# Attention heads of the first chunks in three units instead of four, and one DVE step of the second chunks moved

## The chip, the cores and the metric

The kernel runs on one core of a Trainium2 chip. The metric is the time of one execution in device microseconds (us). A core has TensorE (PE in the rows; its weight loads are PEld), VectorE (DVE), ScalarE (ACT), GpSimd (POOL) and SyncE (SP). Each works through its own list of instructions in order; they wait for each other through semaphores. PSUM has eight banks of 512 fp32 columns on 128 partitions; TensorE writes its results there.

## The reference

Two fused layers for x of shape (2, 1024, 256). Layer 0 is a memory attention beside an fp8 gated FFN. Layer 1 is a causal attention with a compressed key and value beside a mixture of low-rank experts. The change touches only the attention of layer 1:

```python
x = x + attn0(layernorm(x)) + ffn0(layernorm(x))
xn = layernorm(x)
att = einsum('bhqd,bhkd->bhqk', qf, k) * scale + causal      # H = 16 heads
att = softmax(att)
y = einsum('bhqk,bhkd->bhqd', att, v)                        # 128 per head
x = x + y.reshape(B, T, H * VD) @ wo + ffn1(xn)
```

## The kernel before

A batch entry of 1024 tokens is worked off in two chunks of 512 queries (`CH`), so there are four passes n = 0 to 3; c = n % 2. A first chunk (c = 0) sees 512 keys, which are four key blocks of 128; a second chunk (c = 1) sees 1024 keys, eight blocks. Each pass runs layer 0, then the experts of layer 1, then the queries, then the 16 heads of the attention.

The engines go through the heads by lists of steps, one step per head h, each cut into units (before: one key block j). Heads 0 and 1 and the last two are written out, the ones between run in a loop of two heads per turn. In a step, TensorE makes the rough scores of head h+1 (`rough_scores`, L1373 and the mask L1376, banks 0 and 1 in turn), the scores of head h with the keys on the partitions (`scores`, L1386 to L1388, three bf16 products for one fp32 product), then subtracts each query's maximum (`less_max`: mask L1396, L1398), and three units later multiplies the weights with the values (`values`, L1413 to L1416). A score of unit j lies in bank 2 + j % 4.

VectorE finds the row maxima of head h+1 (`row_max`, L983); GpSimd spreads them on a diagonal (`diagonal_max`, L345), which `less_max` of head h+1 multiplies in. ScalarE takes the exponential twice (`exps`, L559 into PH in bf16, L560 in place), VectorE subtracts the two (`p_low`, L996), which gives the low part PL. In a first chunk key block j has only the queries from j on: 512, 384, 256 and 128 columns.

When a head's values are done, ScalarE copies the context out of its bank (`copy_context`, L568; bank 6 for even heads, 7 for odd ones), VectorE inverts the sum (`invert`, L1001) and GpSimd multiplies (`context`, L355). After each pair of heads TensorE turns the result (`turn_context`, L1425, four fp32 transposes into bank 7), ScalarE makes its high part (`context_high`, L572) and VectorE its low part (`context_low`, L1007). Bank 7 is also the context bank of the odd heads, so the first `values` of an odd head waits for `context_low` (semaphore `ctl_ready`). For the last pair bank 3 is used.

Of the kernel before, what the change touches and what calls it, by code (L numbers as in the profile page):

```python
# [5 lines left out]
B, T, D = 2, 1024, 256  # L6
# [28 lines left out]
def fused_two_layers(nc, x_in, const_in, wq0_in, wo0_in, mem_in, mnorm_in, mrow_in, bw_in, bwself_in,  # L35
# [6 lines left out]
    with ctx:  # L42
# [104 lines left out]
        PH = cut.take(RING * CH // 2, bf16).rearrange("p (b n) -> p b n", b=RING)  # L147
        PL = cut.take(RING * CH // 2, bf16).rearrange("p (b n) -> p b n", b=RING)
# [92 lines left out]
        def score_bank(j):  # L241
            return 2 + j % RING
# [55 lines left out]
        def _(pool):  # L298
# [11 lines left out]
            for n in range(B * NC):  # L310
# [22 lines left out]
                def diagonal_max(h, par):  # L333
# [7 lines left out]
                    if not (isinstance(h, int) and h < 2):  # L341
                        pool.wait_ge(S["st_ready"], jn(h, 0) - NJ)
                    elif n and isinstance(h, int):
                        pool.wait_ge(S["st_ready"], jn(0, 0))
# [47 lines left out]
        def _(act):  # L392
# [93 lines left out]
            def layer1(n):  # L486
# [65 lines left out]
                def exps(h, j):  # L552

                    w0 = max(0, j - TPC * c) * 128
                    i, p = jn(h, j), j % RING
                    act.wait_ge(S["st_ready"], i + 1)
                    if not (isinstance(h, int) and h == 0 and j < RING):
                        act.wait_ge(S["pv_done"], i - RING + 1)
                    nc.scalar.activation(PH[:, p, w0:CH], ps[:, score_bank(j), w0:CH], ACT.Exp)  # L559
                    nc.scalar.activation(ps[:, score_bank(j), w0:CH], ps[:, score_bank(j), w0:CH], ACT.Exp) \  # L560
                        .then_inc(S["ph_ready"], 1)

                def copy_context(h, par):

                    act.wait_ge(S["pv_done"], jn(h, NJ - 1) + 1)
# [4 lines left out]
                def context_high(pair, bank=7):  # L570
# [3 lines left out]
                                   ps[:, bank, :]).then_inc(S["cth_ready"], 1)  # L574
# [11 lines left out]
                with act.Fori(1, H // 2 - 1) as hp:  # L586
                    step(hp * 2, 0, pair=hp - 1 if c else None)
                    step(hp * 2 + 1, 1, pair=None if c else hp - 1)
                step(H - 2, 0, pair=H // 2 - 2 if c else None)
                step(H - 1, 1, pair=None if c else H // 2 - 2)  # L590
                copy_context(H - 1, 1)
                context_high(H // 2 - 1, 3)
# [10 lines left out]
        def _(dve):  # L603
# [247 lines left out]
            def layer1(n):  # L851
# [140 lines left out]
                def p_low(h, j):  # L992
                    w0 = max(0, j - TPC * c) * 128
                    p = j % RING
                    dve.wait_ge(S["ph_ready"], jn(h, j) + 1)
                    v.tensor_tensor(PL[:, p, w0:CH], ps[:, score_bank(j), w0:CH], PH[:, p, w0:CH], ALU.subtract) \  # L996
# [6 lines left out]
                def context_low(pair, bank=7):  # L1003
# [3 lines left out]
                    v.tensor_tensor(at(QTL), ps[:, bank, :], at(QTH), ALU.subtract).then_inc(S["ctl_ready"], 1)  # L1007

                def step(h, par, pair=None, first=False, last=False):

                    for j in range(NJ):
                        if not last:
                            for u in units(j):
                                row_max(h + 1, 1 - par, u)
                        if c and not last and j == NJ - 2:
                            join_max(h + 1, 1 - par)
                        if j >= 1:
                            p_low(h, j - 1)
                        elif not first:
                            p_low(h - 1, NJ - 1)  # L1020
# [5 lines left out]
                        if first and n + 1 < B * NC and j == 0:  # L1026
                            dve.wait_ge(x_loaded[(n + 1) % NC], ((n + 1) // NC) * 16 + 16)
                            row_stats(n + 1, 0)
                        if last and n + 1 < B * NC and j == ROWS_SLOT[c]:
# [15 lines left out]
                with dve.Fori(1, H // 2 - 1) as hp:  # L1045
                    step(hp * 2, 0, pair=hp - 1 if c else None)
                    step(hp * 2 + 1, 1, pair=None if c else hp - 1)
                step(H - 2, 0, pair=H // 2 - 2 if c else None)
                step(H - 1, 1, pair=None if c else H // 2 - 2, last=True)
                p_low(H - 1, NJ - 1)  # L1050
                invert(H - 1)
                context_low(H // 2 - 1, 3)
# [11 lines left out]
        def _(pe):  # L1064
# [170 lines left out]
            def layer1(n):  # L1235
# [143 lines left out]
                def scores(h, j):  # L1379

                    t0 = max(0, j - TPC * c)
                    if isinstance(h, int) and h == 0 and j < 2:
                        pe.wait_ge(S["qtl_ready"], n * 16 + 15 + j)
                    dst, key = ps[:, score_bank(j), t0 * 128:CH], slice(j * 128, j * 128 + 128)
                    qh, ql = query(QTH, h, t0, TPC), query(QTL, h, t0, TPC)
                    mm(dst, KTH[:, key], qh, start=True, stop=False)  # L1386
                    mm(dst, KTH[:, key], ql, start=False, stop=False)  # L1387
                    mm(dst, KTL[:, key], qh, start=False, stop=False)  # L1388

                def less_max(h, par, j):  # L1390

                    t0 = max(0, j - TPC * c)
                    if j == 0:
                        pe.wait_ge(S["maxd_ready"], n * H + h + 1)
                    if j >= TPC * c:
                        mm(ps[:, score_bank(j), t0 * 128:t0 * 128 + 128], maskb[:, :], identb[:, :],  # L1396
                           start=False, stop=False)
                    mm(ps[:, score_bank(j), t0 * 128:CH], onesb[:, :],  # L1398
                       maxd[:, par, t0:TPC, :].rearrange("p t c -> p (t c)"), start=False, stop=True) \
                        .then_inc(S["st_ready"], 1)  # L1400

                def values(h, par, j, turned=None):

                    if j == 0 and not (isinstance(h, int) and h < 2):
                        pe.wait_ge(S["cv_ready"], n * H + h - 1)
                    if j == 0 and turned is not None:
                        pe.wait_ge(S["ctl_ready"], n * (H // 2) + turned)
                    pe.wait_ge(S["pl_ready"], jn(h, j) + 1)


                    for t in range(max(0, j - TPC * c), TPC):
                        dst, tok = context_bank(par)[:, t, :], slice(t * 128, t * 128 + 128)
                        mm(dst[:, 0:65], PH[:, j % RING, tok], LAT[:, j, 0:65],  # L1413
                           start=j == 0 and t == 0, stop=False)
                        mm(dst[:, 0:64], PH[:, j % RING, tok], LAT[:, j, 65:129], start=False, stop=False)  # L1415
                        last = mm(dst[:, 0:65], PL[:, j % RING, tok], LAT[:, j, 0:65], start=False,  # L1416
# [153 lines left out]
```

## Time and profile before

| what | value |
|---|---|
| three runs | 1102.34, 1103.07, 1104.30 us, median 1103.07 |
| profiled execution | 1102.96 us, its span 1101.0 us |
| busy share of the span | PE 87%, PEld 56%, DVE 75%, ACT 52%, POOL 15% |
| chain that ended last | PE 62%, DVE 19%, issue 7%, ACT 7%, ACTq 3%, POOL 1% |
| mean granted TensorE clock | 0.955 of full speed |
| heads of the first chunks | about 198 to 278 us and 708 to 789 us |
| heads of the second chunks | about 412 to 577 us and 924 to 1089 us |

The first chunks' heads take some 80 us each, the second chunks' some 165 us each. The busy shares are means over stages with quite different limits; the two kinds of heads have to be read each by itself.

### The profile page before, as it was taken

The numbers are of one execution on the slowest core, as the hardware profiler recorded it, in microseconds if no ns is written. First come the engines' busy times: TensorE is split into PE (matmuls) and PEld (weight loads), VectorE is DVE, ScalarE is ACT, GpSimd is POOL, SyncE is SP. The second block draws the span as 40 slices with busy tenths as digits, with TensorE's granted clock in tenths as the row PEclk, the third lists the DMA queues.
The fourth block names the chain that finished last, engine by engine and source line by source line (L and its number), as shares of the span: only waits on it lengthen the run. The fifth ranks groups of instructions, "written<-read, shape, count | busy, mean of one in ns | idle before, by whom it ended". The sixth has DMA issues, their size and how long they took to land.

```text
span 1101.0 us, 24387 instructions
## 1 busy us (share of the span) xinstructions
PE 960.8 (87%) x8854; PEld 621.2 (56%) x8974; DVE 826.7 (75%) x1755; ACT 572.3 (52%) x1173; POOL 169.9 (15%) x217
## 2 busy tenths in 40 slices
PE   2858799889878989999999799898897998999998
PEld 1724464666444646666664546466555554666666
DVE  0778749877676599888877676977677679888884
ACT  0343225667432247777774333566551345777774
POOL 0000003332000131111110002332200022111110
PEclk9568899999999999999999899999998999999999
DMA  9700000000001000000000000000000000000000
GB/s 356 231 0 1 1 1 1 1 0 1 1 0 39 1 1 2 1 0 0 0 2 1 30 10 1 1 1 0 1 1 19 1 1 1 2 0 0 0 1 20
DMA packets 12434, 20.14 MB, mean 18 GB/s; under 512 B 1692, under 2 KB 10764, under 8 KB 11860
## 3 DMA queue, kind: packets, MB, share of 16 engines
q1 hardware_dynamic: 6976, 11.94, 3.1%
q10 hardware_dynamic: 5396, 7.35, 1.9%
q8 instruction: 42, 0.69, 0.3%
q14 instruction: 20, 0.16, 0.1%
HBM read 17.19 MB, written 2.10 MB: 18 GB/s over the span
## 4 chain that ended last, share of the span: by engine, by line
PE 62%; DVE 19%; issue 7%; ACT 7%; ACTq 3%; POOL 1%; DVEq 0%; POOLq 0%; another core or an unknown queue 0%
PE ps L1387 6%; PE ps L1118 5%; PE ps L1373 5%; PE ps L1398 5%; PE ps L1119 5%; PE ps L1388 5%; PE ps L1120 5%; PE ps L1386 4%; PE ps L1413 3%; PE ps L1415 3%; PE ps L1416 3%; ACTq L394 2%; DVE arena L948 2%; PE ps L1174 2%; PE ps L1160 2%
## 5 line engine op out<-in xcount | busy, mean ns | idle before, releaser
L559 ACT ACTIVATE arena<-ps 128x512 bf16<-128x512 f32 (+3 forms) x384 | 188.9, 492 | 124.1 <-PE ps L1398 115.7
L983 DVE TENSOR_REDUCE pm<-ps 128x1 f32<-128x512 f32 (+3 forms) x384 | 207.3, 551 | 42.4 <-PE ps L1376 28.2
L996 DVE TENSOR_TENSOR arena<-ps,arena 128x512 bf16<-128x512 f32 (+3 forms) x384 | 208.8, 553 | 25.0 <-ACT ps L560 19.0
L560 ACT ACTIVATE ps<-ps 128x512 f32<-128x512 f32 (+3 forms) x384 | 188.0, 490 | 0.0
L1413 PE MATMUL ps<-LAT,arena 128*128 128x65 bf16 x1152 | 144.2, 193 | 17.8 <-ACT arena L568 6.2
L1415 PE MATMUL ps<-LAT,arena 128*128 128x64 bf16 x1152 | 145.1, 195 | 0.0
L1416 PE MATMUL ps<-LAT,arena 128*128 128x65 bf16 x1152 | 143.3, 192 | 0.0
L1387 PE MATMUL ps<-arena,KTH 128*128 (+4 forms) x384 | 125.6, 327 | 3.2
L1413 PEld LDWEIGHTS ps<-LAT,arena 128*128 128x128 bf16 x1152 | 109.1, 96 | 33.7 <-ACT arena L568 10.9
L1398 PE MATMUL ps<-maxd,onesb 128*128 128x512 bf16 (+3 forms) x382 | 124.8, 327 | 2.6 <-POOL maxd L345 2.6
L1388 PE MATMUL ps<-arena,KTL 128*128 (+4 forms) x384 | 125.6, 327 | 0.0
L1415 PEld LDWEIGHTS ps<-LAT,arena 128*128 128x128 bf16 x1152 | 108.1, 97 | 26.4
L1373 PE MATMUL ps<-KTH,arena 128*128 128x512 bf16 (+3 forms) x356 | 112.3, 322 | 7.3 <-DVE pm L983 4.6
L1416 PEld LDWEIGHTS ps<-LAT,arena 128*128 128x128 bf16 x1152 | 109.0, 99 | 0.0
L1386 PE MATMUL ps<-arena,KTH 128*128 (+4 forms) x322 | 102.0, 317 | 0.7 <-DVE arena L961 0.4
L323 POOL TENSOR_TENSOR arena<-arena,const 128x256 f32<-128x256 f32 x64 | 48.5, 758 | 207.8 <-ACT arena L529 205.6
L529 ACT COPY arena<-ps 128x512 f32<-128x512 f32 x64 | 37.5, 585 | 66.5 <-PE ps L1120 66.5
L355 POOL TENSOR_TENSOR arena<-arena,linv 128x256 f32<-128x256 f32 x64 | 39.2, 613 | 192.7 <-DVE linv L1001 192.7
L1396 PE MATMUL ps<-identb,maskb 128*128 128x128 bf16 x256 | 56.4, 220 | 0.4
L1339 PE MATMUL ps<-const,arena 128*128 128x128 f32 x256 | 41.7, 285 | 16.7 <-DVE arena L955 16.5
L1376 PE MATMUL ps<-maskb,identb 128*128 128x128 bf16 x256 | 55.1, 219 | 0.0
L1398 PEld LDWEIGHTS ps<-maxd,onesb 128*128 128x128 bf16 x384 | 37.5, 98 | 30.1 <-POOL maxd L345 6.2
(225 smaller groups left out, 2059.4 us busy)
## 6 DMA issues: line engine op xcount, KB each, us to landing
arena<-wo_dram ACTq DMA_DIRECT2D x1, 2048.0 KB, 3.9
xg<-x_dram SPq DMA_DIRECT2D x4, 512.0 KB, 8.1
arena<-wqT_dram ACTq DMA_DIRECT2D x1, 2048.0 KB, 15.6
arena<-wg_dram SPq DMA_DIRECT2D x1, 2048.0 KB, 17.9
out_dram<-xg SPq DMA_DIRECT2D x4, 512.0 KB, 2.9
arena<-wgu_dram SPq DMA_DIRECT2D x1, 1376.0 KB
const<-const_dram SPq DMA_DIRECT2D x1, 1216.0 KB, 10.1
arena<-wqr_dram ACTq DMA_DIRECT2D x1, 1024.0 KB, 19.4
```

The lines of the kernel that those rows point to most:

```text
L559: nc.scalar.activation(PH[:, p, w0:CH], ps[:, score_bank(j), w0:CH], ACT.Exp)
L560: nc.scalar.activation(ps[:, score_bank(j), w0:CH], ps[:, score_bank(j), w0:CH], ACT.Exp) \
L983: v.tensor_reduce(pm[:, par, j:j + 1], ps[:, bank, 0:w], AX.X, ALU.max, negate=True) \
L996: v.tensor_tensor(PL[:, p, w0:CH], ps[:, score_bank(j), w0:CH], PH[:, p, w0:CH], ALU.subtract) \
L1373: last = mm(ps[:, bank, 0:w], query(QTH, h, t, t + 1), KTH[:, half * 512:half * 512 + w], start=True, stop=half < c)
L1386: mm(dst, KTH[:, key], qh, start=True, stop=False)
L1387: mm(dst, KTH[:, key], ql, start=False, stop=False)
L1388: mm(dst, KTL[:, key], qh, start=False, stop=False)
L1398: mm(ps[:, score_bank(j), t0 * 128:CH], onesb[:, :], maxd[:, par, t0:TPC, :].rearrange("p t c -> p (t c)"), start=False, stop=True) \
L1413: mm(dst[:, 0:65], PH[:, j % RING, tok], LAT[:, j, 0:65], start=j == 0 and t == 0, stop=False)
L1415: mm(dst[:, 0:64], PH[:, j % RING, tok], LAT[:, j, 65:129], start=False, stop=False)
L1416: last = mm(dst[:, 0:65], PL[:, j % RING, tok], LAT[:, j, 0:65], start=False, stop=j == NJ - 1 and t == TPC - 1)
```

## The change

First chunks (c = 0): key blocks 1 and 3 become one unit. Block 1 takes columns 128 to 511 of a bank and block 3 columns 0 to 127, so a head has three units of 512, 512 and 256 columns in place of four of 512, 384, 256 and 128. Three score banks (2, 4 and 5) hold them, and six weight buffers in place of four (three per head, for two heads). As the lag of `values` stays at three units, a head's values now all run in the next head's step. The turned context gets bank 3 to itself (bank 2 for the last pair), and the turn moves from the second unit of an odd step to the first unit of the next even step. `copy_context` moves to the end of a step, `invert` to the first unit of the step after. `scores` waits for the low part of the head before in the same unit (`pl_ready`), as it overwrites its bank. The mask's product moves from `less_max` to `scores`, ahead of the wait for the diagonal. Heads 2 and 3 are written out ahead of the loop.

Second chunks (c = 1): `context_low` moves from the last unit of an even step to the second unit of the odd step behind it. Its bank stays 7.

```diff
+        UNITS = ((((0, 0, 0),), ((1, 1, 128), (3, 3, 0)), ((2, 2, 256),)),
+                 tuple(((j, max(0, j - TPC), max(0, j - TPC) * 128),) for j in range(2 * TPC)))
...
-        def score_bank(j):
-            return 2 + j % RING
+        def score_bank(c, u):
+            return 2 + u % RING if c else (2, 4, 5)[u]
+        def weight_buffer(c, par, u):
+            return u % RING if c else 3 * par + u
+        def turned_bank(c, pair):
+            final = isinstance(pair, int) and pair == H // 2 - 1
+            return (3 if final else 7) if c else (2 if final else 3)
...
                 def step(h, par, pair=None, first=False):                 # ScalarE
-                    for j in range(NJ):
-                        if j == 3 and not first:
+                    for u in range(NU):
+                        if c and u == 3 and not first:
                             copy_context(h - 1, 1 - par)
-                        if pair is not None and j == (7 if c else 2):
+                        if pair is not None and u == (7 if c else 1):
                             context_high(pair)
-                        exps(h, j)
+                        exps(h, par, u)
+                    if not c and not first:
+                        copy_context(h - 1, 1 - par)
...
                 def step(h, par, pair=None, first=False, last=False):     # VectorE
...
-                        if j == 3 and not first:
+                        if c and u == 3 and not first:
                             invert(h - 1)
-                        if pair is not None and j == (7 if c else 2):
+                        if not c and u == 0 and not (isinstance(h, int) and h < 2):
+                            invert(h - 2)
+                        if pair is not None and u == (1 if c else 2):
                             context_low(pair)
...
-                with dve.Fori(1, H // 2 - 1) as hp:
-                    step(hp * 2, 0, pair=hp - 1 if c else None)
-                    step(hp * 2 + 1, 1, pair=None if c else hp - 1)
+                with dve.Fori(1 if c else 2, H // 2 - 1) as hp:
+                    step(hp * 2, 0, pair=None if c else hp - 2)
+                    step(hp * 2 + 1, 1, pair=hp - 1 if c else None)
...
+                def scores(h, u):                                         # TensorE
+                    if isinstance(h, int) and h == 0:
+                        if u < 2:
+                            pe.wait_ge(S["qtl_ready"], n * 16 + 15 + u)
+                    elif not c:
+                        pe.wait_ge(S["pl_ready"], unit_number(b, c, h, u) - NU + 1)
+                    for k, (j, t0, at) in enumerate(UNITS[c][u]):
...
+                        if j >= TPC * c:
+                            mm(dst[:, 0:128], maskb[:, :], identb[:, :], start=False, stop=False)
...
-                        if pair is not None and j == (6 if c else 1):
+                        if pair is not None and u == (6 if c else 0):
                             turn_context(pair)
...
+                with pe.Fori(1 if c else 2, H // 2 - 1) as hp:
+                    step(hp * 2, 0, pair=hp - 1 if c else hp - 2)
+                    step(hp * 2 + 1, 1, turned=hp)
+                step(H - 2, 0, pair=H // 2 - 2 if c else H // 2 - 3)
+                step(H - 1, 1, turned=H // 2 - 1, last=True)
+                if not c:
+                    turn_context(H // 2 - 2)
+                for u in range(NU - LAG, NU):
+                    values(H - 1, 1, u)
```

TensorE's list in the loop of the first chunks, before, at the end of the odd step: the scores of key block 3, then the first values of the odd head itself.

```order
L1386 REGISTER_ALU
L1386 MATMUL ps<-arena,KTH 128x128
L1387 ISA
L1387 MATMUL ps<-arena,KTH 128x128
L1388 MATMUL ps<-arena,KTL 128x128
L1396 MATMUL ps<-identb,maskb 128x128
L1398 MATMUL ps<-maxd,onesb 128x128
L1413 MATMUL ps<-LAT,arena 128x65 [waits pl_ready,ctl_ready,cv_ready]
L1415 MATMUL ps<-LAT,arena 128x64
```

The same list now, in the second unit of the odd step (L1425 to L1429 are the scores and their mask, L1436 `less_max`, L1454 `values`): key block 3 stands behind block 1.

```order
L1427 MATMUL ps<-arena,KTL 128x384
L1429 MATMUL ps<-identb,maskb 128x128
L1425 REGISTER_ALU
L1425 MATMUL ps<-arena,KTH 128x128
L1426 ISA
L1426 MATMUL ps<-arena,KTH 128x128
L1427 MATMUL ps<-arena,KTL 128x128
L1429 MATMUL ps<-identb,maskb 128x128
L1436 MATMUL ps<-maxd,onesb 128x384
L1436 MATMUL ps<-maxd,onesb 128x128
L1447 REGISTER_ALU
L1454 MATMUL ps<-LAT,arena 128x65 [waits pl_ready]
```

The values there belong to the head before, and the wait for `ctl_ready` is gone from `values`; in the first chunks it is left only at the turn itself.

VectorE's list in the loop of the second chunks, before, from the end of the even step (the last two low parts, then `context_low`) into the odd step's row maxima.

```order
L996 TENSOR_TENSOR arena<-ps,arena 128x384 [waits ph_ready]
L995 REGISTER_ALU
L996 TENSOR_TENSOR arena<-ps,arena 128x256 [waits ph_ready]
L1004 REGISTER_ALU
L1007 ISA [waits cth_ready]
L1007 REGISTER_ALU
L1007 TENSOR_TENSOR arena<-ps,arena 128x512
L981 ISA
L983 TENSOR_REDUCE pm<-ps 128x1 [waits rough_ready]
L981 REGISTER_ALU
L983 TENSOR_REDUCE pm<-ps 128x1 [waits rough_ready]
```

The same list now, in the odd step (L1008 is `row_max`, L1022 `p_low`, L1033 `context_low`).

```order
L1006 REGISTER_ALU
L1008 TENSOR_REDUCE pm<-ps 128x1 [waits rough_ready]
L1021 REGISTER_ALU
L1022 TENSOR_TENSOR arena<-ps,arena 128x128 [waits ph_ready]
L1006 REGISTER_ALU
L1008 TENSOR_REDUCE pm<-ps 128x1 [waits rough_ready]
L1021 REGISTER_ALU
L1022 TENSOR_TENSOR arena<-ps,arena 128x512 [waits ph_ready]
L1030 REGISTER_ALU
L1033 ISA [waits cth_ready]
L1033 REGISTER_ALU
L1033 TENSOR_TENSOR arena<-ps,arena 128x512
```

`context_low` stands behind three row maxima and two low parts that it stood ahead of.

## Rows read from the trace of the kernel before

**Rows 1.** Busy us by stretch (PE, PEld, DVE, ACT, POOL), granted clock, DMA share, GB/s.

```profile
197.00:276.00 79.00, 70.47 (x898) 51.21 (x911) 61.22 (x156) 54.77 (x149) 25.21 (x31) 0.99 0.00 1
412.00:577.00 165.00, 158.98 (x2000) 107.55 (x2032) 143.29 (x299) 124.91 (x279) 26.85 (x34) 1.00 0.00 1
```

**Rows 2.** Timeline, first chunk, one step of TensorE: start, us, engine, line, operation [idle].

```profile
227.23 0.38 PE L1398 MATMUL ps<-maxd,onesb 128*128 128x512 bf16 x1
...
228.83 0.38 PE L1373 MATMUL ps<-KTH,arena 128*128 128x512 bf16 x1
...
229.69 0.22 PE L1386 MATMUL ps<-arena,KTH 128*128 x1
...
229.96 0.19 PE L1413 MATMUL ps<-LAT,arena 128*128 128x65 bf16 x1
...
230.33 0.22 PE L1373 MATMUL ps<-KTH,arena 128*128 128x128 bf16 x1
...
231.39 0.10 PEld L1396 LDWEIGHTS ps<-identb,maskb 128*128 128x128 bf16 x1 [0.47 <-POOL maxd L345]
```

**Rows 3.** Timeline, first chunk, TensorE at the end of an odd step.

```profile
726.28 0.20 PE L1413 MATMUL ps<-LAT,arena 128*128 128x65 bf16 x1 [0.98 <-DVE arena L1007]
```

**Rows 4.** Timeline, first chunk: the turn, and the way from row maximum to diagonal.

```profile
228.85 0.69 DVE L996 TENSOR_TENSOR arena<-ps,arena 128x512 bf16<-128x512 f32 x1
...
230.29 1.04 POOL L345 TENSOR_TENSOR maxd<-identb,pm 128x512 bf16<-128x512 bf16 x1 [3.77 <-DVE pm L983]
...
233.06 0.63 PE L1425 MATMUL ps<-const,arena 128*128 128x128 f32 x4
233.52 0.38 PE L1373 MATMUL ps<-KTH,arena 128*128 128x512 bf16 x1
...
234.00 0.69 DVE L983 TENSOR_REDUCE pm<-ps 128x1 f32<-128x512 f32 x1 [0.24 <-PE ps L1376]
...
234.85 1.04 POOL L345 TENSOR_TENSOR maxd<-identb,pm 128x512 bf16<-128x512 bf16 x1 [2.94 <-PE ps L1398]
```

**Rows 5.** Timeline, ScalarE: first exponential of heads 1 and 15, both first chunks.

```profile
202.80 0.60 ACT L559 ACTIVATE arena<-ps 128x512 bf16<-128x512 f32 x1 [1.34 <-PE ps L1398]
...
272.84 0.60 ACT L559 ACTIVATE arena<-ps 128x512 bf16<-128x512 f32 x1 [0.61 <-PE ps L1398]
...
714.03 0.60 ACT L559 ACTIVATE arena<-ps 128x512 bf16<-128x512 f32 x1 [2.65 <-PE ps L1398]
...
783.76 0.60 ACT L559 ACTIVATE arena<-ps 128x512 bf16<-128x512 f32 x1 [0.61 <-PE ps L1398]
```

**Rows 6.** Timeline, VectorE at the end of the first chunk's last head.

```profile
276.32 0.68 DVE L1007 TENSOR_TENSOR arena<-ps,arena 128x512 bf16<-128x512 f32 x1
276.92 0.42 DVE L996 TENSOR_TENSOR arena<-ps,arena 128x256 bf16<-128x256 f32 x1
```

**Rows 7.** Timeline, second chunks, TensorE: values and the rough scores behind them.

```profile
443.24 0.39 PE L1373 MATMUL ps<-KTH,arena 128*128 128x512 bf16 x1 [0.67 <-DVE pm L983]
...
452.84 0.19 PE L1413 MATMUL ps<-LAT,arena 128*128 128x65 bf16 x1
...
453.12 0.38 PE L1373 MATMUL ps<-KTH,arena 128*128 128x512 bf16 x1
...
463.18 0.19 PE L1413 MATMUL ps<-LAT,arena 128*128 128x65 bf16 x1
...
464.05 0.39 PE L1373 MATMUL ps<-KTH,arena 128*128 128x512 bf16 x1 [0.43 <-DVE pm L983]
...
954.76 0.39 PE L1373 MATMUL ps<-KTH,arena 128*128 128x512 bf16 x1 [0.30 <-DVE pm L983]
```

**Rows 8.** Timeline, second chunk, VectorE around the low part of the context.

```profile
462.62 0.69 DVE L1007 TENSOR_TENSOR arena<-ps,arena 128x512 f32 x1 [0.69 <-ACT arena L572]
...
465.08 0.68 DVE L996 TENSOR_TENSOR arena<-ps,arena 128x512 bf16<-128x512 f32 x1
...
466.53 0.69 DVE L996 TENSOR_TENSOR arena<-ps,arena 128x512 bf16<-128x512 f32 x1 [0.42 <-ACT ps L560]
```

More of the change, by code:

```diff
@@ L1001, in invert, with context_low @@
                     v.reciprocal(linv[:, :], cv[:, :, 64]).then_inc(S["linv_ready"], 1)
-                def context_low(pair, bank=7):
+                def context_low(pair):
                     dve.wait_ge(S["cth_ready"], n * (H // 2) + pair + 1)
@@ L1044, in layer1 @@
                 step(1, 1)
-                with dve.Fori(1, H // 2 - 1) as hp:
[L1046 to L1050, printed above, removed]
+                if not c:
+                    step(2, 0)
+                    step(3, 1)
+                with dve.Fori(1 if c else 2, H // 2 - 1) as hp:
+                    step(hp * 2, 0, pair=None if c else hp - 2)
+                    step(hp * 2 + 1, 1, pair=hp - 1 if c else None)
+                step(H - 2, 0, pair=None if c else H // 2 - 3)
+                step(H - 1, 1, pair=H // 2 - 2 if c else None, last=True)
+                p_low(H - 1, 1, NU - 1)
+                if not c:
+                    invert(H - 2)
+                    context_low(H // 2 - 2)
                 invert(H - 1)
-                context_low(H // 2 - 1, 3)
+                context_low(H // 2 - 1)
             layer0(0, None)
@@ new lines, in less_max @@
+                def less_max(h, par, u):
+                    if u == 0:
+                        pe.wait_ge(S["maxd_ready"], n * H + h + 1)
+                    for k, (j, t0, at) in enumerate(UNITS[c][u]):
+                        last = mm(ps[:, score_bank(c, u), at:at + (TPC - t0) * 128], onesb[:, :],
+                                  maxd[:, par, t0:TPC, :].rearrange("p t c -> p (t c)"), start=False,
+                                  stop=k == len(UNITS[c][u]) - 1)
+                    last.then_inc(S["st_ready"], 1)
@@ L1405, in values @@
+                def values(h, par, u, turned=None):
+                    if u == 0 and not (isinstance(h, int) and h < 2):
                         pe.wait_ge(S["cv_ready"], n * H + h - 1)
[L1406 removed]
+                    if c and u == 0 and turned is not None:
                         pe.wait_ge(S["ctl_ready"], n * (H // 2) + turned)
[L1408 to L1416, printed above, removed]
[L1417 removed]
+                    pe.wait_ge(S["pl_ready"], unit_number(b, c, h, u) + 1)
+                    p = weight_buffer(c, par, u)
+                    for k, (j, t0, at) in enumerate(UNITS[c][u]):
+                        for t in range(t0, TPC):
+                            dst, tok = context_bank(par)[:, t, :], slice(at + (t - t0) * 128, at + (t - t0) * 128 + 128)
+                            mm(dst[:, 0:65], PH[:, p, tok], LAT[:, j, 0:65], start=u == 0 and t == 0, stop=False)
+                            mm(dst[:, 0:64], PH[:, p, tok], LAT[:, j, 65:129], start=False, stop=False)
+                            last = mm(dst[:, 0:65], PL[:, p, tok], LAT[:, j, 0:65], start=False,
+                                      stop=u == NU - 1 and t == TPC - 1)
```

140 lines of the change are left out of this document (67 added, 73 removed).

## The prediction

> **What bounds the kernel now.** I read the busy time by stretch first, then the timeline of one head in each kind of chunk, engine by engine, and followed back every idle time of TensorE to what ended it.
>
> In the first chunk's heads TensorE is busy 70.47 of 79 us, VectorE 61.22, ScalarE 54.77, GpSimd 25.21, at a granted clock of 0.99 [rows 1]. No engine is full, so waits set the time. There are two of them. At the end of each odd step TensorE idles 0.98 us until `context_low` has freed bank 7 [rows 3]; this row is one of twelve, six in each first chunk, of 0.98 or 1.03 us. And ahead of `less_max` it idles 0.47 us until GpSimd has made the diagonal [rows 2].
>
> In the second chunk's heads TensorE is busy 158.98 of 165 us [rows 1]. The one wait that comes again in its loop stands in the odd steps: the rough scores wait for a row maximum, 0.43 us in a typical row of the first such chunk, 0.67 us in its first loop turn, 0.30 us in the other second chunk [rows 7]. VectorE is late there because it stood 0.69 us idle for ScalarE's high part, ahead of `context_low` [rows 8].
>
> **First chunks: the new round of one head.** A head's round goes from the `less_max` of its first unit to that of the next head. Two things run in it: TensorE's own list, and the way of the maximum (last rough scores, row maximum, diagonal, `less_max`), which starts in the middle of that list.
>
> The list from `less_max` to the last rough scores (512 wide): before, 228.83 - 227.23 = 1.60 us [rows 2], with 15 products of values in it (9 of key block 1, 6 of block 2). Key block 3's scores, mask and `less_max` come into it: 229.96 - 229.69 = 0.27. So do 9 more products of values, since the first two units now carry 12 each: 12 products take 230.33 - 229.96 = 0.37, so 9 take 0.28 [rows 2]. New: 1.60 + 0.27 + 0.28 = 2.15 us.
>
> The way of the maximum, from those rough scores on: 234.00 - 233.52 = 0.48 until VectorE starts, 0.69 the maximum, 234.85 - 234.69 = 0.16 until GpSimd starts, 1.04 the diagonal [rows 4], and from its end, 230.29 + 1.04 = 231.33, to TensorE at 231.39 another 0.06 [rows 2, 4]. Sum 2.43 us. TensorE's own work in the same time: before, 231.39 - 228.83 = 2.56, wait included; block 3 (0.27) and 12 values (0.37) leave it, 3 values (0.09) and the mask of the first unit (0.05, as block 3's 0.27 is five products of 128 columns) come in: at most 2.06. So TensorE stands and waits at least 0.37 us, and the maximum's way sets the round: 2.15 + 2.43 = 4.58 us.
>
> The turn (233.52 - 233.06 = 0.46 us, [rows 4]) now lies between `less_max` and the last rough scores of even steps, so it lengthens those rounds to 5.04. The wait for `context_low` goes: bank 3 is rewritten only a pair later, and `context_high` and `context_low` find their input ready.
>
> From the first exponential of head 1 to that of head 15 are 14 rounds, 6 of them with a turn (steps 4 to 14; the last pair but one is turned behind the last step): 14 x 4.58 + 6 x 0.46 = 66.9 us. Before: 272.84 - 202.80 = 70.0 and 783.76 - 714.03 = 69.7 [rows 5]. Gain 3.1 + 2.8 = 5.9 us. Even rounds gain nothing from the merged unit; the plain ones even grow a little, since the list ahead of the last rough scores is longer. It is the odd rounds' bank wait that pays.
>
> The end of the chunk hangs on VectorE's list: there `context_low` stood ahead of the last low parts and the reciprocal (276.92 - 276.32 = 0.60 us), and now comes behind; the merged unit's low part is 128 columns wider, (0.69 - 0.42) / 2 = 0.13 [rows 4, 6]. Gain 0.47, in two chunks 0.9.
>
> What I cost at nothing here. ScalarE loses two instructions a head and VectorE one; neither sets the round, so that gives nothing. The new wait of `scores` for `pl_ready` has the rest of the step queued behind it, and then ScalarE and everything after. In the first unit the low part is ready 228.85 + 0.69 - 227.23 = 2.3 us after `less_max` [rows 2, 4], and is wanted about 4.58 - 0.7 = 3.9 us after it (0.7 for the thirteen times 128 columns of scores and mask ahead of the next `less_max`). In the third unit VectorE has, from the end of the row maximum, a low part, in even steps `context_low`, two row maxima and the low part itself to do, some 0.6 us each or less, and is done about 4.2 us after the last rough scores; it is wanted at about 4.58 + 0.3. So 0.7 to 1.6 us cover that wait; if VectorE slipped by more, the excess would come onto the round once a head. `copy_context` at the end of ScalarE's step and `invert` a step later have a whole step before the next copy. Two more heads of written-out code per chunk lie where steps of the same length were written out already. For all this together I take 0, with bounds of -1 and +3 us (0.1 us a head on 28 rounds, about the 0.06 to 0.16 us of one handing-over in the way of the maximum).
>
> **Second chunks.** Without the wait, values to rough scores take 453.12 - 452.84 = 0.28 us; with it, 464.05 - 463.18 = 0.87, so 0.59 is lost where the row says 0.43 idle (the end of a matmul is modelled, which hides 0.16) [rows 7]. So 0.67 idle means 0.83 lost, and 0.30 means 0.46. There are six loop turns in each second chunk: 0.83 + 5 x 0.59 = 3.8 and 6 x 0.46 = 2.8. With `context_low` two units later, ScalarE has long made the high part, and VectorE goes on to the row maxima at once. What is late next: `context_low` then pushes the following row maximum and low part by 0.6 us. Right behind, VectorE idled 0.42 us for an exponential [rows 8], which takes up most of it, and TensorE needs those row maxima two units later, more than 1 us on. The first `values` of the odd head, which wait for `ctl_ready`, stand another two units behind. Gain 6.5 us; bounds 0 (VectorE's push comes out again at the diagonal of the next head) and 6.5.
>
> **The sum** against the profiled execution's 1102.96 us: 5.9 + 0.9 + 6.5 = 13.3 us, so 1089.7 us. That execution lies 0.1 us below the median of the runs, which is less than the rounding here.
>
> **The rivals.**
> (a) The first chunks gain nothing. The new rounds average 66.9 / 14 = 4.78 us against 5.00 before, so 0.22 us more on each would eat the gain. For it: three handings-over stand in the way of the maximum, and a longer list. Against: each piece is read from a row. Time: 1102.96 - 6.5 = 1096.5.
> (b) The second chunks gain nothing, as above: VectorE is busy 143.29 of 165 us there [rows 1], so a push of 0.6 us might live on until the diagonal. Against: the 0.42 us idle next to it. Time: 1102.96 - 6.8 = 1096.2.
> (c) The way of the maximum is shorter than I put it and TensorE's own list bounds the first chunks: 2.15 + 2.06 = 4.2 us a head, 28 x 0.37 = 10 us less: about 1079.
> (d) Slower: TensorE's clock falls to its lower level in the first chunks, since it now stops once in every head, with three banks to go round. Its list of 4.2 us would take 8.4, so 3.8 us more per head; from 13.3 / 3.8 = 3.5 such heads on, of 32, the kernel is slower, and a whole chunk of 16 would give 1089.7 + 61 = about 1150. Against: the clock is 0.99 before, with a stop of about 1 us in every pair and 0.47 us in others [rows 1 to 3], and the stops get shorter. The Trainium skill (TensorE: Matmul & The Clock Gate, "A second HAM failure mode: psum-queue depth-cycling") tells of a kernel that cycled through PSUM banks with small idles between its groups of matmuls and whose clock swung between the two levels. By that rule this case would be (d); the trace of before, which has such stops and keeps its clock, does not agree with it.
> (e) The change does what it says, but other stages shift against it, and nothing measurable is left.
>
> **How the numbers follow.** Forecast 0.73, (a) 0.09, (b) 0.08, (c) 0.04, (d) 0.03, (e) 0.03. A measurement can tell 0.2%, which is 2.2 us, so all of the forecast, (a), (b) and (c) count as faster; some of (a) and (e) may come with more loss than I put. Faster 0.93, within 0.2% 0.03, slower 0.04. The forecast's own bounds are 1088.7 and 1092.7; (a) and (b) end at 1096.5. On the low side I allow a third of (c). Range 1085.5 to 1096.
>
> **What would show it.** In the profile after: the idle of TensorE that names `context_low` is gone from the first chunks; the first exponentials of following heads lie 4.6 us apart, 5.0 where a turn lies between; ahead of each first `less_max` TensorE waits 0.4 to 0.5 us for GpSimd; no wait for the low part stands ahead of `scores`. In the second chunks VectorE no longer idles for the high part, and the rough scores of the odd steps start 0.28 us behind the values; a pair is shorter by 0.46 to 0.59 us. I am wrong if the rounds are 4.8 us or longer, if they are near 4.2 us, or if the wait in the second chunks comes back at another line.

## The result, and the profile after

Four executions of the changed kernel took 1086.93 to 1089.18 us, median 1087.67; the kernel before, run beside it, 1102.34 to 1108.12 us, median 1103.68. The ratio is 0.985, with a 95% interval of 0.9824 to 0.9875. The forecast was 1089.7 us, 13.3 us less than before; the medians lie 16.0 us apart, so the kernel became faster as forecast and by some 2 us more. The profiled execution took 1087.90 us, 15.06 us less than the profiled one of before.

Two lines of the page after: the busy time of each engine in its span of 1086.1 us, and the chain that ended last.

```profile
PE 965.8 (89%) x8974; PEld 618.3 (57%) x8974; DVE 820.6 (76%) x1723; ACT 568.5 (52%) x1109; POOL 170.8 (16%) x217
...
PE 65%; DVE 19%; ACT 5%; issue 5%; ACTq 3%; POOL 2%; POOLq 0%; DVEq 0%
```

TensorE's share rises from 87% to 89%, and "issue" in the chain falls from 7% to 5%. The same by stretch, after (columns as in [rows 1]): heads of the first and of the second first chunk, then of both second chunks.

```profile
197.00:276.00 79.00, 73.74 (x946) 52.59 (x945) 61.14 (x146) 53.63 (x119) 26.22 (x33) 1.00 0.00 1
409.00:570.00 161.00, 159.78 (x2035) 107.40 (x2034) 142.00 (x297) 124.97 (x279) 26.83 (x33) 1.00 0.00 1
706.00:778.00 72.00, 69.34 (x908) 49.77 (x907) 55.00 (x128) 50.50 (x112) 23.65 (x29) 1.00 0.00 1
912.00:1072.00 160.00, 159.88 (x2036) 107.67 (x2037) 140.41 (x284) 124.89 (x279) 25.11 (x32) 1.00 0.00 1
```

In the 79 us of [rows 1] TensorE is now busy 73.74 us where it was 70.47, and in the second chunks it hardly stops. The clock stays at its upper level in all four.

One head of the first chunk, after, in the timeline of all the engines that the way of the maximum passes; it answers to [rows 2] and [rows 4].

```profile
221.74 0.39 PE L1436 MATMUL ps<-maxd,onesb 128*128 128x512 bf16 x1
...
223.90 0.38 PE L1407 MATMUL ps<-KTH,arena 128*128 128x512 bf16 x1
...
224.38 0.69 DVE L1008 TENSOR_REDUCE pm<-ps 128x1 f32<-128x512 f32 x1 [0.32 <-PE ps L1410]
...
225.23 1.04 POOL L361 TENSOR_TENSOR maxd<-identb,pm 128x512 bf16<-128x512 bf16 x1 [1.93 <-DVE pm L1008]
...
226.33 0.10 PEld L1436 LDWEIGHTS ps<-maxd,onesb 128*128 128x128 bf16 x1 [0.35 <-POOL maxd L361]
...
226.93 0.63 PE L1465 MATMUL ps<-const,arena 128*128 128x128 f32 x4
...
231.39 0.39 PE L1436 MATMUL ps<-maxd,onesb 128*128 128x512 bf16 x1
```

From `less_max` (L1436) to the last rough scores (L1407, 512 wide) it is 2.16 us, and from there to the next `less_max` 2.43 us: 0.48 to VectorE, 0.69 the maximum, 0.16 to GpSimd, 1.04 the diagonal, 0.06 to TensorE. The round takes 4.59 us, the next one, with the turn (L1465) in it, 5.06. Ahead of that `less_max` (its weight load is shown) TensorE waits 0.35 us for the diagonal. The wait for `context_low` of [rows 3] is gone. The waits of the weight loads, 205 to 265 us, after (us in total, times, longest):

```profile
PEld ps L1436 <- POOL maxd L361: 5.1, 13, 0.5
PEld ps L1407 <- issue: 2.5, 10, 0.3
```

Every head waits for the diagonal. The other line are rough scores that wait for a bank to be read; they stand behind the last wide rough scores, so they run beside the way of the maximum and cost nothing.

ScalarE's marks of the first chunks after, in answer to [rows 5]: the first exponential of heads 0, 1 and 15 and the last copy of a context.

```profile
197.87 0.60 ACT L578 ACTIVATE arena<-ps 128x512 bf16<-128x512 f32 x1 [0.98 <-PE ps L1436]
...
203.39 0.60 ACT L578 ACTIVATE arena<-ps 128x512 bf16<-128x512 f32 x1 [2.45 <-PE ps L1436]
...
270.35 0.60 ACT L578 ACTIVATE arena<-ps 128x512 bf16<-128x512 f32 x1 [0.84 <-PE ps L1436]
...
275.31 0.38 ACT L586 COPY arena<-ps 128x260 f32<-128x260 f32 x1 [1.16 <-POOL arena L371]
...
702.21 0.60 ACT L578 ACTIVATE arena<-ps 128x512 bf16<-128x512 f32 x1 [1.76 <-PE ps L1436]
...
706.96 0.60 ACT L578 ACTIVATE arena<-ps 128x512 bf16<-128x512 f32 x1 [1.79 <-PE ps L1436]
...
773.90 0.60 ACT L578 ACTIVATE arena<-ps 128x512 bf16<-128x512 f32 x1 [0.84 <-PE ps L1436]
...
778.86 0.38 ACT L586 COPY arena<-ps 128x260 f32<-128x260 f32 x1 [1.16 <-POOL arena L371]
```

The second chunks after: TensorE's values and the rough scores behind them, and VectorE around the low part of the context, in answer to [rows 7] and [rows 8].

```profile
438.57 0.19 PE L1454 MATMUL ps<-LAT,arena 128*128 128x65 bf16 x1
...
438.85 0.38 PE L1407 MATMUL ps<-KTH,arena 128*128 128x512 bf16 x1
...
440.57 0.68 DVE L1033 TENSOR_TENSOR arena<-ps,arena 128x512 f32 x1
...
441.50 0.68 DVE L1022 TENSOR_TENSOR arena<-ps,arena 128x512 bf16<-128x512 f32 x1
```

Rough scores follow the values after 0.28 us, and VectorE stands idle neither ahead of `context_low` (L1033) nor of the low part behind it: the push has eaten the 0.42 us of [rows 8].

From such marks (starts of ScalarE's rows) comes the whole account, in us:

| stretch | before | after | gain | predicted |
|---|---|---|---|---|
| 1st first chunk, head 0 to head 1 | 4.69 | 5.52 | -0.83 | 0 |
| head 1 to head 15 | 70.04 | 66.96 | 3.08 | 3.1 |
| head 15 to the last copy | 5.43 | 4.96 | 0.47 | 0.47 |
| 2nd first chunk, head 0 to head 1 | 5.58 | 4.75 | 0.83 | 0 |
| head 1 to head 15 | 69.73 | 66.94 | 2.79 | 2.8 |
| head 15 to the last copy | 5.43 | 4.96 | 0.47 | 0.47 |
| 1st second chunk, first exponential to last copy | 163.15 | 159.36 | 3.79 | 3.8 |
| 2nd second chunk, the same | 161.38 | 158.57 | 2.81 | 2.8 |
| all else in the execution | | | 1.65 | 0 |

The heads gave 13.41 us where 13.3 was forecast. That the heads come out so near is in part chance: the two terms of 0.83 us, which the forecast does not have, cancel. Of the 1.65 us of all else, 1.23 lie at one place, the end of the second first chunk: from the last copy to `context_high` it was 792.45 - 789.19 = 3.26 us before and is 780.89 - 778.86 = 2.03 after. The other 0.42 are for the most part what is left of gains of 0.2, 0.6 and 0.6 us and a loss of 1.1 us in the stages outside the heads, which no part of the change touches. The transposes in the timeline of before:

```profile
788.03 0.19 PE L1413 MATMUL ps<-LAT,arena 128*128 128x65 bf16 x1 [1.81 <-issue]
...
789.62 1.94 PE L1128 MATMUL ps<-const,arena 128*128 128x128 f32 x8 [0.51 <-ACT arena L568]
791.35 1.06 PE L1425 MATMUL ps<-const,arena 128*128 128x128 f32 x4
```

The stretches of the transposes in the two first chunks of before, with the granted clock as the last column but two:

```profile
789.60:792.40 2.80, 2.78 (x12) 2.39 (x12) 0.18 (x1) 0.00 (x0) 0.61 (x1) 0.52 0.00 0
278.60:280.40 1.80, 1.56 (x12) 1.27 (x12) 0.18 (x1) 0.15 (x2) 0.61 (x1) 1.00 0.00 0
```

And the timeline after:

```profile
777.65 0.20 PE L1454 MATMUL ps<-LAT,arena 128*128 128x65 bf16 x1 [0.56 <-DVE arena L1022]
...
779.29 1.09 PE L1162 MATMUL ps<-const,arena 128*128 128x128 f32 x8 [0.91 <-ACT arena L586]
780.22 0.63 PE L1465 MATMUL ps<-const,arena 128*128 128x128 f32 x4
```

Before, TensorE stopped for 1.81 us ahead of the last values, and the transposes then ran at 0.52 of full speed, nearly all of it the lower of the clock's two levels; after, it stops for 0.56 and 0.91 us and the transposes run at full speed.

### The profile page after: what moved, and what is told of

It is laid out like the page before. It is cut to its first block, busy times and chain, and to the rows that moved or that the text cites. A ratio compares the mean times of both kernels' runs of the same rounds, so it can differ in the third digit from the quotient of the medians.

```text
span 1086.1 us, 24390 instructions
## 1 busy us (share of the span) xinstructions
PE 965.8 (89%) x8974; PEld 618.3 (57%) x8974; DVE 820.6 (76%) x1723; ACT 568.5 (52%) x1109; POOL 170.8 (16%) x217
## 4 chain that ended last, share of the span: by engine, by line
PE 65%; DVE 19%; ACT 5%; issue 5%; ACTq 3%; POOL 2%; POOLq 0%; DVEq 0%
PE ps L1436 6%; PE ps L1152 6%; PE ps L1407 5%; PE ps L1425 5%; PE ps L1426 5%; PE ps L1427 5%; PE ps L1154 5%; PE ps L1153 5%; PE ps L1455 3%; PE ps L1454 3%; PE ps L1456 3%; ACTq L410 3%; DVE arena L973 2%; PE ps L1208 2%; PE ps L1194 2%
## 5 line engine op out<-in xcount | busy, mean ns | idle before, releaser
L1008 DVE TENSOR_REDUCE pm<-ps 128x1 f32<-128x512 f32 (+3 forms) x384 | 206.5, 551 | 52.9 <-PE ps L1410 29.9
L578 ACT ACTIVATE arena<-ps 128x512 bf16<-128x512 f32 (+1 forms) x352 | 183.3, 521 | 115.8 <-PE ps L1436 109.9
L1022 DVE TENSOR_TENSOR arena<-ps,arena 128x512 bf16<-128x512 f32 (+1 forms) x352 | 204.2, 588 | 16.3 <-ACT ps L579 14.1
L579 ACT ACTIVATE ps<-ps 128x512 f32<-128x512 f32 (+1 forms) x352 | 181.8, 517 | 0.0
L1454 PE MATMUL ps<-LAT,arena 128*128 128x65 bf16 x1152 | 141.2, 193 | 1.9 <-DVE arena L1022 1.9
L1455 PE MATMUL ps<-LAT,arena 128*128 128x64 bf16 x1152 | 142.0, 195 | 0.0
L1456 PE MATMUL ps<-LAT,arena 128*128 128x65 bf16 x1152 | 140.4, 191 | 0.0
L1425 PE MATMUL ps<-arena,KTH 128*128 (+4 forms) x384 | 125.3, 326 | 0.5 <-DVE arena L986 0.2
L1426 PE MATMUL ps<-arena,KTH 128*128 (+4 forms) x384 | 125.3, 326 | 0.0
L1436 PE MATMUL ps<-maxd,onesb 128*128 128x512 bf16 (+3 forms) x384 | 120.4, 327 | 5.3 <-POOL maxd L361 4.3
L1407 PE MATMUL ps<-KTH,arena 128*128 128x512 bf16 (+3 forms) x384 | 120.2, 326 | 4.2 <-DVE pm L1008 2.5
L1454 PEld LDWEIGHTS ps<-LAT,arena 128*128 128x128 bf16 x1152 | 109.0, 96 | 19.0 <-DVE arena L1022 2.2
L1436 PEld LDWEIGHTS ps<-maxd,onesb 128*128 128x128 bf16 x384 | 36.2, 98 | 39.1 <-POOL maxd L361 18.8
L1429 PE MATMUL ps<-identb,maskb 128*128 128x128 bf16 x256 | 56.1, 219 | 0.0
```

The lines of the kernel that those rows point to most:

```text
L578: nc.scalar.activation(PH[:, p, cols], s, ACT.Exp)
L579: nc.scalar.activation(s, s, ACT.Exp).then_inc(S["ph_ready"], 1)
L1008: v.tensor_reduce(pm[:, par, j:j + 1], ps[:, bank, 0:w], AX.X, ALU.max, negate=True) \
L1022: v.tensor_tensor(PL[:, p, cols], ps[:, score_bank(c, u), cols], PH[:, p, cols], ALU.subtract) \
L1407: last = mm(ps[:, bank, 0:w], query(QTH, h, t, t + 1), KTH[:, half * 512:half * 512 + w], start=True, stop=half < c)
L1425: mm(dst, KTH[:, key], qh, start=k == 0, stop=False)
```

## The experiments

The kernel before, run beside them, had a median of 1103.48 us with the first four and of 1103.10 us with the last two.

**The second chunks undone.** Theory: the two parts of the change are independent, and the second is worth 6.5 us.

```diff
-                        if pair is not None and u == (1 if c else 2):
+                        if pair is not None and u == (7 if c else 2):
                             context_low(pair)
...
-                    step(hp * 2, 0, pair=None if c else hp - 2)
-                    step(hp * 2 + 1, 1, pair=hp - 1 if c else None)
+                    step(hp * 2, 0, pair=hp - 1 if c else hp - 2)
+                    step(hp * 2 + 1, 1)
... (the last two heads likewise)
```

> The changed kernel with the second chunks' low part of the context back in the last unit of the even step, so that only the first chunks are changed. Theory (the wait of VectorE for the high part is what the second chunks lost, 0.59 us a pair in one and 0.46 us in the other): 6.5 to 7 us slower than the changed kernel, about 1094.5 us; the rough scores of the odd steps wait 0.3 to 0.7 us for a row maximum again. Rival (the two parts overlap, or the gain is all in the first chunks): within 2 us of the changed kernel.

Measured: median 1094.19 us (1092.95 to 1096.69, six runs), ratio to before 0.9912 (0.9897 to 0.9928): 6.5 us more than with both parts. Three copies of contexts, a second chunk's heads, with the second part undone:

```profile
442.99 0.38 ACT L586 COPY arena<-ps 128x260 f32<-128x260 f32 x1
452.86 0.38 ACT L586 COPY arena<-ps 128x260 f32<-128x260 f32 x1
463.67 0.38 ACT L586 COPY arena<-ps 128x260 f32<-128x260 f32 x1
```

They lie 9.87 and 10.81 us apart; with the whole change, 9.87 and 10.34 (442.42, 452.29, 462.63). So each odd step is 0.47 us shorter, and rival (b) falls. The expected 0.59 us did not come in either second chunk: the rough scores wait 0.30 us in all twelve loop turns, also in the chunk where [rows 7] has 0.43. In the loops the second part is thus worth 2 x 2.84 = 5.7 us here, and in the first of the two chunks 0.96 of its 3.79 us had come with the first part alone (162.19 us against 163.15), so there the two parts overlap. What made the wait longer in that chunk before stays open. The profile has 1.9 us more between heads 0 and 1 of the last pass (11.25 us, 9.32 with the whole change), where the granted clock is 0.53 over the first 4 us; the 6.5 us of the medians need not be the loops alone.

**The second part alone, on the kernel before.**

```diff
-                        if pair is not None and j == (7 if c else 2):
+                        if pair is not None and j == (1 if c else 2):
                             context_low(pair)
...
-                    step(hp * 2, 0, pair=hp - 1 if c else None)
-                    step(hp * 2 + 1, 1, pair=None if c else hp - 1)
+                    step(hp * 2, 0)
+                    step(hp * 2 + 1, 1, pair=hp - 1)
... (the last two heads likewise)
```

> The kernel before with only the second chunks' part: the low part of the context in the second unit of the odd step. Theory: 6.5 to 7 us faster than before, about 1097 us, and the first chunks' pairs stay at 10.3 to 10.4 us. Rival (the second part helps only together with the first): no change against before.

Measured: median 1099.38 us (1095.32 to 1103.74, twelve runs), ratio 0.9961 (0.9946 to 0.9977), 4.1 us by medians. In the profile the second chunks' heads gained 3.80 and 2.81 us, 6.6 together as before, and the first chunks' nothing. What was missing lay in a stage that the edit doesn't touch, from the last copy of the third pass to the first exponential of the fourth: 138.50 us where it was 135.51. The 10.2 us from the transposes at its start on (the granted clock is the last column but two), with the edit:

```profile
786.30:796.50 10.20, 8.61 (x20) 4.60 (x19) 2.51 (x4) 2.10 (x3) 0.61 (x1) 0.50 0.00 0
```

and in the kernel before:

```profile
789.70:799.90 10.20, 8.61 (x34) 5.21 (x35) 3.70 (x7) 3.13 (x5) 0.61 (x1) 0.83 0.00 0
```

TensorE is busy 8.61 us in both, but for 20 matmuls in the one and 34 in the other. With the edit the clock stays at its lower level for all of the 10.2 us; before, it is back at 1.00 from 793.1 us on. So this one execution gave 3.0 us back there, by the clock. It is not this execution alone: the mean granted clock of the twelve runs is 0.947 to 0.956, with a median of 0.9535, and that of the 17 runs of before beside them 0.955 to 0.959, with a median of 0.956. A difference of 0.0025 means some 5.5 us more at half speed in 1100, an estimate of up to 2.7 us lost, the size of what the medians miss. Why the runs of this kernel have the lower clock stays open.

**Key block 3 beside block 2.** Theory: the round is the list from `less_max` to the last rough scores, plus 2.43. If block 3 sits with block 2 instead of block 1, its products leave the first of these. Rival (c) has the round bound by TensorE's list and unmoved.

```diff
-        UNITS = ((((0, 0, 0),), ((1, 1, 128), (3, 3, 0)), ((2, 2, 256),)),
+        UNITS = ((((0, 0, 0),), ((1, 1, 128),), ((2, 2, 256), (3, 3, 128))),
...
-                                      stop=u == NU - 1 and t == TPC - 1)
+                                      stop=u == NU - 1 and t == TPC - 1 and k == len(UNITS[c][u]) - 1)
```

> The changed kernel with key block 3 put beside block 2 instead of block 1: units of 512, 384 and 384 columns. Nothing is left out. Theory (the way from the last rough scores over the row maximum and the diagonal sets the round of a head): TensorE's list ahead of the last rough scores gets shorter by 0.27 us of block 3 and 0.09 us of three products of values, so the round falls from 4.59 us to that of TensorE's own list, some 4.3 to 4.4 us: about 28 x 0.23 = 6 us faster than the changed kernel, 1081 us, and the wait for GpSimd ahead of the first subtraction of the maximum all but goes. Rival (TensorE's list, or ScalarE and VectorE with the three banks, sets the round, whatever stands where in it): within 1.5 us of the changed kernel.

Measured: median 1077.53 us (1076.52 to 1078.34, five runs), ratio 0.9761 (0.9744 to 0.9778), 10.1 us under the changed kernel's median. One head of the first chunk in TensorE's timeline:

```profile
223.38 0.39 PE L1436 MATMUL ps<-maxd,onesb 128*128 128x512 bf16 x1
...
225.65 0.38 PE L1407 MATMUL ps<-KTH,arena 128*128 128x512 bf16 x1
...
228.07 0.39 PE L1436 MATMUL ps<-maxd,onesb 128*128 128x512 bf16 x1
```

and the waits of the weight loads, 205 to 265 us:

```profile
PEld ps L1436 <- POOL maxd L361: 4.3, 14, 0.5
```

This is a round with the turn: 2.27 + 2.42 = 4.69, the plain one 4.22. The way of the maximum is as long as before, 2.42; the list ahead of it is 0.36 shorter (5.06 - 2.43 = 2.63 with the change). TensorE still waits once a head, so even at 4.22 its own list doesn't bound. Two things in the expectation were wrong: it had the round longer than it came out, since I took that list as longer than it is (next run), and it had the wait for GpSimd all but gone, where 4.3 us of the 5.1 are left.

**All rough scores in the first two units.** Theory: with the widest rough scores one unit sooner, the diagonal is ready in time and TensorE's own list shows.

```diff
+                    if not c:
+                        return ((0, 1), (2, 3), ())[j]
                     return (0, 1) if j == 0 else (j + 1,) if j + 1 < NJ else ()
```

(in both lists of units, TensorE's and VectorE's)

> The changed kernel with the last two rough scores of a head both in the second unit of the first chunks' steps (and their row maxima there too on VectorE), instead of one in the second and one in the third. Theory (the way of the maximum sets the round): it starts some 1.3 us earlier and so is covered; TensorE's own list sets the round, 4.3 to 4.4 us instead of 4.59, and where a turn lies between 4.8 instead of 5.06: about 6 us faster than the changed kernel, 1081 us, with no wait for GpSimd left. Rival (TensorE's list already sets the round): no change. Rival (the low part of the first unit, which now stands behind two row maxima on VectorE, is late and the scores of the next head wait for their bank): slower, 0.3 us or more a head, 1096 us.

Measured: median 1078.12 us (1076.79 to 1078.95, five runs), ratio 0.9764 (0.9746 to 0.9781). TensorE's timeline over two rounds of the loop (`less_max` is L1440 here, the rough scores L1411):

```profile
218.14 0.38 PE L1440 MATMUL ps<-maxd,onesb 128*128 128x512 bf16 x1
219.14 0.33 PE L1411 MATMUL ps<-KTH,arena 128*128 128x384 bf16 x1 [0.25 <-DVE pm L1010]
...
222.76 0.38 PE L1440 MATMUL ps<-maxd,onesb 128*128 128x512 bf16 x1
...
227.31 0.38 PE L1440 MATMUL ps<-maxd,onesb 128*128 128x512 bf16 x1
```

No wait for GpSimd is left. The round with the turn (222.76 to 227.31) takes 4.55 us, the other 4.62, some 0.5 more than its work (below) by a new wait: rough scores behind a row maximum that VectorE makes late (219.14, and again at 228.31). What stands ahead of it in VectorE's timeline:

```profile
227.29 0.68 DVE L1035 TENSOR_TENSOR arena<-ps,arena 128x512 f32 x1
227.89 0.61 DVE L1010 TENSOR_REDUCE pm<-ps 128x1 f32<-128x128 f32 x2
```

It is `context_low` (L1035), 0.68 us ahead of the two row maxima. The wait of the second chunks before has come up in the first chunks, with the same remedy. The rounds ahead of the loop, without a turn and without this wait, take 4.08 us: that is TensorE's own list. So the time came near the 1081 us of the expectation partly by chance: that list is 0.2 to 0.3 us shorter than expected, and the new wait, which neither the theory nor a rival had, takes some of it back.

**The same, with the low part of the context a step later.**

```diff
-                    step(hp * 2, 0, pair=None if c else hp - 2)
-                    step(hp * 2 + 1, 1, pair=hp - 1 if c else None)
+                    step(hp * 2, 0)
+                    step(hp * 2 + 1, 1, pair=hp - 1 if c else hp - 2)
```

> The kernel with the early rough scores, and in the first chunks' loop the low part of the context one step later: last on VectorE in the odd step instead of the even one. Theory: what was left in the odd steps (0.25 us idle of TensorE, 0.5 us lost, for a row maximum that stood behind the low part) goes, and TensorE's own list sets every round, 4.1 us, 4.55 where a turn lies between: a pair takes 8.65 us instead of 9.17, about 6 us faster than with the early rough scores alone, 1072 us. Rival (VectorE's list as a whole is late, not the one instruction ahead of the maxima): the wait moves to the even steps and the time stays at 1078 us.

Measured: median 1075.05 us (1072.99 to 1075.84, five runs), ratio 0.9736 (0.9711 to 0.9761): the fastest of all, 12.6 us under the changed kernel. TensorE's timeline:

```profile
218.36 0.38 PE L1440 MATMUL ps<-maxd,onesb 128*128 128x512 bf16 x1
...
222.44 0.38 PE L1440 MATMUL ps<-maxd,onesb 128*128 128x512 bf16 x1
...
227.21 0.38 PE L1440 MATMUL ps<-maxd,onesb 128*128 128x512 bf16 x1
```

The odd rounds are 4.08 now, TensorE's list. The turn's rounds are 4.77 where 4.08 + 0.46 = 4.54 was wanted. The turn is what waits. TensorE's weight load of it, and the VectorE row ahead of it:

```profile
231.27 0.68 DVE L1035 TENSOR_TENSOR arena<-ps,arena 128x512 f32 x1
...
232.07 0.20 PEld L1469 LDWEIGHTS ps<-const,arena 128*128 128x128 f32 x2 [0.15 <-issue]
```

`context_low` of the pair before ends at 231.95, and the turn, which overwrites its bank, starts 0.12 us on. The other thing that the turn waits for, GpSimd's product, had ended at 228.91. That the low part is the cause is read from this order; no run tried it. At 0.17 to 0.23 us in eight of the twelve rounds with a turn it makes 1.6 of the 3 us that the expectation was missed by. Another 0.9 is that the late maximum had cost five rounds a chunk and not six.

**The bank freed sooner in the kernel before, nothing merged.** Theory: it is the odd rounds' wait for bank 7 that pays, not the merged unit.

```diff
-                        if pair is not None and j == (7 if c else 2):     # ScalarE
+                        if pair is not None and j == (7 if c else 1):
                             context_high(pair)
...
+                        if pair is not None and not c and j == 2:        # VectorE
+                            context_low(pair)
                         if j >= 1:
                             p_low(h, j - 1)
...
-                        if pair is not None and j == (7 if c else 2):
+                        if pair is not None and c and j == 7:
                             context_low(pair)
...
-                        if pair is not None and j == (6 if c else 1):     # TensorE
+                        if pair is not None and j == (6 if c else 0):
                             turn_context(pair)
```

> The kernel before with four units, four banks and the turned context in bank 7, but in the first chunks the turn a unit sooner, its high part a unit sooner on ScalarE and its low part ahead of the low part of unit 1 on VectorE, so that bank 7 comes free about 0.46 us sooner in every odd step. Theory (the odd rounds lose what TensorE waits for the bank): the wait of 1.0 us shrinks to about 0.5, twelve times 0.46 us, 5 to 6 us faster than before, about 1098 us. Rival (what the change gave the first chunks came from fewer, wider units, not from the bank): no change against before.

Measured: median 1097.92 us (1096.21 to 1102.22, ten runs) beside 1103.10 for before, ratio 0.9949 (0.9933 to 0.9965). TensorE's timeline at the end of an odd step, in answer to [rows 3]:

```profile
225.25 0.19 PE L1415 MATMUL ps<-LAT,arena 128*128 128x65 bf16 x1 [0.56 <-issue]
```

The stop is 0.56 us in the odd steps of this chunk, where it was 1.03, and 0.52 in those of the other, where it was 0.98. ScalarE's first exponential of heads 1 and 15 in the second first chunk:

```profile
711.63 0.60 ACT L559 ACTIVATE arena<-ps 128x512 bf16<-128x512 f32 x1 [2.64 <-PE ps L1400]
...
779.16 0.60 ACT L559 ACTIVATE arena<-ps 128x512 bf16<-128x512 f32 x1 [0.61 <-PE ps L1400]
```

These fourteen rounds take 67.5 us instead of 69.7, and those of the first one 67.9 instead of 70.0: 4.3 us together, less than the 5 to 6 expected. The median gained 5.2 us; in this run, too, the transposes at the end of the second first chunk ran at full clock, worth 1.24 us. So half of the bank wait alone gives 4.3 us in rounds where the whole change gives 5.9. A bank of its own takes the rest of the wait away. What the merged unit gives by itself no run shows; the run with block 3 beside block 2 shows that, where the change put it, it cost 0.37 us a round.

## Why the prediction was right, point by point

- The round of a first-chunk head: 2.15 + 2.43 = 4.58 and 5.04 us with a turn were forecast, 2.16 + 2.43 = 4.59 and 5.06 came. Fourteen rounds 66.9, measured 66.96 and 66.94. Ahead of `less_max` TensorE waits 0.35 to 0.41 us in eleven of thirteen rows, a little under the 0.4 to 0.5 that was to show it. That the way of the maximum sets the round, and not TensorE's list, is shown by the block-3 run: a shorter list ahead of the last rough scores shortened the round by as much (5.06 to 4.69), with the wait for GpSimd still there. Rivals (a) and (c) fall.
- The bank: only six of the twelve stops ahead of an odd head's first values name `context_low` in the trace; the other six, those of 1.03 us, name `copy_context` (L568). There, too, `context_low` ends last, at 225.35 for the stop that ends at 225.45, with the copy done at 225.13. In the last run above the copy ends at 225.39, after those values have started at 225.25, so they don't wait for it. The reading stands.
- The end of the chunk: 0.47 forecast and 0.47 measured, twice, from head 15's first exponential to the last copy. TensorE's stop ahead of the last values there is 1.81 us before and 0.56 after.
- The low part's wait (`pl_ready` ahead of `scores`) shows nowhere among the waits: priced at nothing, and nothing it cost.
- The second chunks: 3.8 + 2.8 us forecast, 3.79 + 2.81 measured. With it undone the medians say 6.5 us, the loops of the profile 5.7.
- Rival (d), the lower clock: the heads run at 1.00 in all four stretches, with a stop of 0.34 to 0.51 us in every head of the first chunks' loop. The rule that I quoted there from the Trainium skill (TensorE: Matmul & The Clock Gate, "A second HAM failure mode: psum-queue depth-cycling") does not show in these heads.
- Where the forecast was off, by 1.8 us in the profiled execution and 2.0 in the median: it had no term for the transposes at the chunk's end (1.23 us), because I read the end of the chunk in the first of the two, where they run at full speed before and after. The rows of the other would have shown 1.94 and 1.06 us where 1.09 and 0.63 are the rule. Nearly all the rest lies in stages that the change doesn't touch.
- Two terms that I had left out cancelled, by chance: from head 0 to head 1 one first chunk lost 0.83 us and the other gained 0.83. In the first, rough scores wait 0.65 and 0.91 us for head 1's row maxima; but the change is not shown to be the cause. In all sixteen first chunks of the eight profiles this stretch goes with the clock just ahead of it: 4.2 to 4.8 us in the nine where the granted clock over the 4 us before head 0's first exponential is 0.57 to 0.71, and 5.1 to 5.6 us in the seven where it is 1.00. The last run above, whose edit leaves these heads as they were, has 5.58 us twice. The two chunks after:

```profile
193.87:197.87 4.00, 2.69 (x18) 1.53 (x18) 3.33 (x7) 1.18 (x3) 0.47 (x1) 1.00 0.00 0
698.21:702.21 4.00, 3.73 (x17) 2.18 (x16) 2.90 (x8) 1.17 (x2) 0.00 (x0) 0.58 0.00 0
```

- The size that was wrong without touching the sum: TensorE's own list was put at 2.15 + 2.06 = 4.21 us at most, and is 4.08. That hid how much was still to be had.

## What to carry to other kernels

Find the one hand-over per round that comes last, write the round as "own list up to the point where that way begins, plus the way", and price a reordering by what it puts ahead of that point. Work moved behind it is free until the own list is the longer, so after such a change the next gain is to move the producer of the way earlier. Read both ends of a chunk in every pass: behind one and the same stop the clock was low in two of four places here.

## What the runs showed of the hardware that was not expected

- After the same stops (1.81 us, then values for 1.1 us, then 0.51 us) the clock stayed at 1.00 in one first chunk of before and was 0.52 in the other, so that twelve fp32 transposes took 2.8 us instead of 1.56 us. With the second part alone the profile has the low clock at the same place (transposes of 1.82 and 1.06 us); with the stop cut to 1.30 or 0.56 us no profile has it. What else differs between the two chunks stays open.
- The stage from `context_high` at the end of the third pass to the fourth's first exponential, which no edit touches, took 131.7 to 132.4 us in seven of the eight profiles, at granted clocks of 0.95 to 0.97, and 135.4 us with the second part alone, at 0.93. That swing is more than many a step is worth; a step is best read in its own stage.
